# Attention kernel: four iterations written out, probs x v in two groups of four chunks per head

### What does this kernel compute?

```python
x = x + _L0_conv_ref(_gn(x), ...)      # layer 0
x = x + _L1_conv_ref(_gn(x), ...)      # layer 1
# inside a layer, with h = 8 heads of 32 channels and t = 1024 positions
attn = jnp.einsum('bhct,bhcs->bhts', q, k) * SCALE
attn = jax.nn.softmax(attn, axis=-1)
out = jnp.einsum('bhts,bhcs->bhct', attn, v)
out = _conv1x1(out.reshape(b, c, h, w), Wp, bp)
```

### What does the change do?

The hardware loop is gone: every engine's program runs through `body(i)` four times, written out, with constants in place of registers. The copies of the late weights and bias, which the loop needed, go with it. `probs` x v runs after steps 3 and 7 alone, four chunks at a time; the last chunk of a head falls into the group of the next head. The denominators stay at step 3, behind the first group. The matmuls of a projection are cut into up to three shares over consecutive steps, which keep clear of the steps of the groups where they can. VectorE's reciprocals of a head move from steps 4 and 5 to step 7, and the product and the split of the head move into the head after; the transposed maxima go to the other accumulator bank. The splits of the projections and ScalarE's normalisations are moved as the tables show.

```diff
 EARLY_AT = {
-    0: ((3, 6), (4, 0), (4, 1, 0), (4, 1, 1)),
-    1: ((4, 2), (4, 2), (4, 3, 0), (4, 3, 1)),
-    2: ((4, 4), (4, 6), (4, 7, 0), (4, 7, 1)),
-    3: ((5, 0), (5, 0), (5, 1, 0), (5, 1, 1)),
-    4: ((5, 2), (5, 4), (5, 5, 0)),
-    5: ((5, 6), (5, 6), (5, 7, 0)),
-    6: ((6, 0), (6, 2), (6, 3, 0)),
-    7: ((6, 4), (6, 4), (6, 5, 0)),
-    8: ((6, 6), (7, 0), (7, 1, 0), (7, 1, 1)),
-    9: ((7, 2), (7, 4), (7, 5, 0), (7, 5, 1)),
+    0: (((4, 0), (4, 1), (4, 2)), (4, 3, 0), (4, 3, 1)),
+    1: (((4, 4), (4, 5), (4, 6)), (4, 7, 0), (4, 7, 1)),
+    2: (((5, 0), (5, 1), (5, 2)), (5, 3, 0), (5, 3, 1)),
+    3: (((5, 4), (5, 5), (5, 6)), (5, 7, 0), (5, 7, 1)),
+    4: (((6, 0),), (6, 1, 0)),
+    5: (((6, 2),), (6, 3, 0)),
+    6: (((6, 4),), (6, 5, 0)),
+    7: (((6, 6),), (6, 7, 0)),
+    8: (((7, 0), (7, 1), (7, 2)), (7, 3, 0), (7, 3, 1)),
+    9: (((7, 4), (7, 5), (7, 6)), (7, 7, 0), (7, 7, 1)),
 }
 LATE_AT = {
-    10: ((0, 0), (0, 0), (0, 1, 0), (0, 1, 1)),
-    11: ((0, 2), (0, 4), (0, 5, 0), (0, 5, 1)),
+    10: (((0, 0), (0, 1), (0, 2)), (0, 3, 0), (0, 3, 1)),
+    11: (((0, 4), (0, 5), (0, 6)), (0, 7, 0), (0, 7, 1)),
 }
 OUT_AT = {
-    0: ((1, 0), (1, 2), (1, 3, 0)),
-    1: ((1, 4), (1, 4), (1, 5, 0)),
-    2: ((1, 6), (1, 6), (1, 7, 0)),
-    3: ((2, 0), (2, 0), (2, 1, 0)),
+    0: (((1, 1), (1, 2)), (1, 3, 1)),
+    1: (((1, 4), (1, 5), (1, 6)), (1, 7, 1)),
+    2: (((2, 0), (2, 1), (2, 2)), (2, 3, 1)),
+    3: (((2, 4), (2, 5)), (2, 6, 0)),
 }
 
 
-
-STATS_AT = {0: (1, 3, 1), 1: (1, 5, 1), 2: (1, 7, 1), 3: (2, 1, 1)}
-AGGREGATE_AT, MEAN_AT, DEVIATION_AT, SECOND_AT = (2, 2, 0), (2, 3), (2, 4, 0), (2, 4, 0)
-VARIANCE_AT, VAR_AT = (2, 5), (2, 6, 0)
-ROOT_BEFORE = (2, 5)
+STATS_AT = {0: (1, 4, 0), 1: (2, 0, 0), 2: (2, 4, 0), 3: (2, 6, 1)}
+AGGREGATE_AT, MEAN_AT, DEVIATION_AT, SECOND_AT = (2, 7, 0), (3, 0), (3, 0, 1), (3, 0, 1)
+VARIANCE_AT, VAR_AT = (3, 1), (3, 1, 1)
+ROOT_BEFORE = (3, 1)
 
 
 NORMED = [(t, u) for u in range(HALVES) for t in range(CT)]
-NORMED_AT = [((3, 0, 0), (3, 1, 0)), ((3, 1, 1), (3, 2, 0)),
-             ((3, 3, 0), (3, 4, 0)), ((3, 5, 0), (3, 6, 0))]
-LOW_AFTER = [(3, 1), (3, 2), (3, 3), (3, 4)]
-
-
-AV_AT = {1: (-2, -1), 3: (0, 1), 5: (2, 3), 7: (4, 5)}
-LEFT = 2
-FIRST_TRANSPOSE_AT = 5
-DEN_AT, TRANSPOSE_AT, EVAC_MAX_AT, INVERT_AT, NORMALIZE_AT = 3, 2, (2, 1), [(4, 0), (5, 0)], (5, 1)
-HIGH_OUT_AT, LOW_OUT_AT = (6, 0), (6, 1)
+NORMED_AT = [((3, 3, 0), (3, 3, 1)), ((3, 4, 1), (3, 5, 1)),
+             ((3, 6, 1), (3, 7, 0)), ((3, 7, 1), (4, 0, 1))]
+LOW_AFTER = [(3, 4), (3, 4), (4, 1), (4, 1)]
+
+
+AV_AT = {3: (-1, 0, 1, 2), 7: (3, 4, 5, 6)}
+LEFT = 1
+SCORE_FIRST = (0, 4)
+FIRST_TRANSPOSE_AT = 4
+DEN_AT, TRANSPOSE_AT, EVAC_MAX_AT = 3, 2, (2, 1)
+
+
+FINISH_SOON = {"invert": [(0, (4, 0)), (0, (5, 0))], "product": [(0, (5, 1))], "high": [(0, (6, 0))], "low": [(0, (6, 1))]}
+FINISH_LATER = {"invert": [(0, (7, 1)), (0, (7, 1))], "product": [(1, (0, 1))], "high": [(1, (1, 0))], "low": [(1, (1, 1))]}
...
+def finishing(what, first, last, h, where):
+
+
+    found = []
+    for back in (2, 1):
+        later, dens_in = back - 1, h - (back - 1)
+        if first and dens_in < 1:
+            continue
+        soon = dens_in == 0 or (last and dens_in == HEADS - 1)
+        found += [(back, n) for n, at in enumerate((FINISH_SOON if soon else FINISH_LATER)[what])
+                  if at == (later, where)]
+    return found
+
+
+def shares(table, where):
+
+    return [(k, n, len(steps[0])) for k, steps in table.items() for n, at in enumerate(steps[0]) if at == where]
...
-            def load_late(i, layer):
-
-                cols = slice(C + P, C + 2 * P)
-
-                sp.wait_ge(proj_mm, PROJ * i)
-                for late, parts in ((w_late_hi, ws_hi), (w_late_lo, ws_lo)):
-                    sp.dma_start(late[:, :, :].bitcast(F32),
-                                 parts[:, layer, :, cols].bitcast(F32)).then_inc(late_in, 16)
...
                     if h == 0:
                         if not first:
+                            regroup(i - 1, HEADS - 2)
                             regroup(i - 1, HEADS - 1)
-                    elif h == 2:
-
-                        regroup(i, 0)
-                        regroup(i, 1)
-                    elif h > 2:
-                        regroup(i, h - 1)
+                    elif h >= 2:
+
+                        regroup(i, h - 2)
+                        if last and h == HEADS - 1:
...
-            body(0, True, False, 0)
-            with sp.Fori(1, ITERS - 1) as i:
-                body(i, False, False, 1)
-            body(ITERS - 1, False, True, 1)
+            for i in range(ITERS):
...
                 pe.wait_ge(max_done, m + 1)
                 if prev:
                     pe.wait_ge(*prev)
+                if m >= 3:
+                    pe.wait_ge(head_done, m - 2)
                 nc.tensor.transpose(max_bank(i, h), neg_max[:, h % 2, :], idn[:, :]).then_inc(max_tr, 1)
...
                 pe.wait_ge(exp_done, UNITS * n + HALVES * (c + 1))
                 if c == 0:
 
-                    if isinstance(n, int) and n == 0:
+                    if n == 0:
                         pe.wait_ge(split_done, 6)
                     wait(pe, head_done, n - 1)
+                    if not (n == 0):
+                        pe.wait_ge(max_evac, HEADS * ITERS if n == HEADS * ITERS - 1 else n + 2)
...
+                            for back, a in finishing("invert", first, last, h, (c, u)):
+                                invert_half(*head_before(i, h, back), a)
+                            for back, _ in finishing("product", first, last, h, (c, u)):
+                                product(*head_before(i, h, back))
+                            for back, _ in finishing("low", first, last, h, (c, u)):
+                                head_out_low(*head_before(i, h, back))
...
+            def products(where, w_parts, x_parts, first, at_end, share, w_moves=False):
+
 
                 pairs = [(w_parts[0], x_parts[0])] if len(w_parts) == 1 else [
                     (w_parts[a].bitcast(F32R), x_parts[b].bitcast(F32R)) for a, b in ((0, 0), (0, 1), (1, 0))]
+                mm = None
                 for n, (w_part, x_part) in enumerate(pairs):
-                    still, moving = (x_part, w_part) if w_moves else (w_part, x_part)
-                    mm = nc.tensor.matmul(where, still, moving, start=start and n == 0,
-                                          stop=stop and n == len(pairs) - 1)
+                    if n in share:
+                        still, moving = (x_part, w_part) if w_moves else (w_part, x_part)
+                        mm = nc.tensor.matmul(where, still, moving, start=first and n == 0,
+                                              stop=at_end and n == len(pairs) - 1)
                 return mm
 
-            def project(i, k, part, layer, prev, prologue=False):
+            def share_of(n, of, total, group, size):
+
+                return [m - size * group for m in range(total * n // of, total * (n + 1) // of)
+                        if m // size == group]
...
-                            if c % 2 == 0:
+                            if c in SCORE_FIRST:
                                 score(i, h, c, u)
                             for ahead, k in max_pieces(first, h, c, u):
                                 if h + ahead < HEADS:
                                     score_for_max(i, h + ahead, k)
                                 elif not last:
                                     score_for_max(i + 1, h + ahead - HEADS, k)
-                            if c % 2 == 1:
+                            if c not in SCORE_FIRST:
...
                         if c == DEN_AT:
-                            if not (last and h == HEADS - 1) and not (first and h == 0):
-
-                                pe.wait_ge(max_evac, HEADS * i + h + 2)
                             if h > 0:
...
-            body(0, True, False, 0, 0)
-            with pe.Fori(1, ITERS - 1) as i:
-                body(i, False, False, 1, 0)
-            body(ITERS - 1, False, True, 1, 1)
+            for i in range(ITERS):
```

More of the change, by code:

```diff
@@ L137, in at_step @@
 def at_step(table, part, where):
-    return [k for k, steps in table.items() if steps[part] == where]
+    return [k for k, steps in table.items() if steps[part:part + 1] == (where,)]
+def finishing(what, first, last, h, where):
[10 more added lines that the diff above has]
+    return [(k, n, len(steps[0])) for k, steps in table.items() for n, at in enumerate(steps[0]) if at == where]
 def attention_blocks(nc, x, w, bias, group_avg, ident, out):
@@ L256, in wait @@
         def wait(eng, s, value):
-            if not isinstance(value, int) or value > 0:
+            if value > 0:
                 eng.wait_ge(s, value)
@@ L278, in max_bank @@
         def max_bank(i, h):
-            if isinstance(i, int) and i == 0 and h <= 1:
+            if i == 0 and h <= 1:
                 return misc[0:CHUNKS, 0:P]
```

(109 more changed lines are left out.)

85 lines of the change are left out of this document (36 added, 49 removed).

### Where does the old version spend its time?

One profiled execution on the slowest core, in us unless ns is written; L12 is line 12 of the kernel. 1 busy time (PEld: TensorE's weight loads), 2 busy tenths in 40 slices (PEclk: granted clock), 3 DMA queues, 4 the chain that ended last, 5 costly groups with the idle time before them and its releaser, 6 DMA issues.

```text
span 590.4 us, 12697 instructions
## 1 busy us (share of the span) xinstructions
PE 549.7 (93%) x4146; PEld 338.9 (57%) x4146; DVE 450.1 (76%) x787; ACT 347.3 (59%) x670; POOL 490.5 (83%) x238
## 2 busy tenths in 40 slices
PE   4988998999999998999997999899999999999996
PEld 4854454566665564566664565456665556555554
DVE  5587888777777897778775888687777778887534
ACT  4415557756665556756563655675666655665681
POOL 3607788998999988989998897889999998989891
PEclk9979999999999999999997999899999999999999
DMA  7630233222234322233331333321233432333002
GB/s 294 142 73 1 54 68 77 51 61 61 65 89 127 73 54 60 51 72 74 73 73 59 93 71 72 74 67 46 56 69 94 123 72 55 82 105 67 19 19 91
DMA packets 24949, 44.68 MB, mean 76 GB/s; under 512 B 5936, under 2 KB 15920, under 8 KB 24880
## 3 DMA queue, kind: packets, MB, share of 16 engines
q1 hardware_dynamic: 24784, 43.55, 29.4%
q10 hardware_dynamic: 96, 0.26, 0.2%
HBM read 4.33 MB, written 2.10 MB: 11 GB/s over the span
## 4 chain that ended last, share of the span: by engine, by line
PE 70%; DVE 17%; issue 6%; ACT 3%; POOL 2%; DMA 2%; DVEq 0%; POOLq 0%; ACTq 0%; SPq 0%
PE score_t L928 19%; PE acc L971 17%; PE score_q L945 15%; PE misc L999 10%; DVE max_part L689 8%; DVE rden L709 4%; PE acc L988 4%; POOL psums L521 2%; ACT probs L632 2%; PE acc L999 1%; DVE xs L731 1%; DVE bn L737 1%; DVE acc L717 1%; DVE qk L796 1%; PE score_t L999 1%
## 5 line engine op out<-in xcount | busy, mean ns | idle before, releaser
L689 DVE TENSOR_REDUCE max_part<-score_q 128x1 f32<-128x512 f32 x512 | 329.2, 678 | 105.9 <-PE score_q L945 103.9
L521 POOL TENSOR_TENSOR psums<-psums,probs 128x1024 f32<-128x1024 f32 x160 | 381.2, 2383 | 17.2 <-ACT probs L632 0.7
L632 ACT ACTIVATE probs<-score_t 128x512 f32<-128x512 f32 x496 | 280.6, 597 | 195.2 <-PE score_t L928 182.5
L928 PE MATMUL score_t<-q_stack,k_stack 97*128 97x512 f32 x496 | 214.1, 434 | 8.6 <-ACT probs L632 4.5
L945 PE MATMUL score_q<-k_stack,q_stack 96*128 96x512 f32 x512 | 204.5, 414 | 15.0 <-DVE max_part L689 13.4
L928 PEld LDWEIGHTS score_t<-q_stack,k_stack 97*128 97x128 f32 x496 | 93.6, 190 | 85.2 <-issue 36.7
L971 PE MATMUL acc<-probs,v_now 128*32 128x256 f32 x2048 | 138.1, 387 | 0.0
L945 PEld LDWEIGHTS score_q<-k_stack,q_stack 96*128 96x128 f32 x512 | 97.8, 192 | 48.8 <-DVE max_part L689 32.0
L521 POOL TENSOR_TENSOR psums<-probs 128x1024 f32<-128x1024 f32 x32 | 76.3, 2385 | 50.1 <-ACT probs L632 48.6
L971 PEld LDWEIGHTS acc<-probs,v_now 128*32 128x32 f32 x2048 | 53.8, 109 | 65.4 <-issue 35.8
L709 DVE RECIPROCAL rden<-acc 128x128 f32<-128x128 f32 x62 | 58.5, 946 | 11.6 <-PE acc L988 11.6
(11 more groups left out here) (139 smaller groups left out, 408.7 us busy)
## 6 DMA issues: line engine op xcount, KB each, us to landing
q_stack<-qk_hi SPq DMA_DIRECT2D x64, 128.0 KB, 2.3
k_stack<-qk_hi SPq DMA_DIRECT2D x62, 128.0 KB, 2.3
attn<-head_out SPq DMA_DIRECT2D x124, 64.0 KB, 2.1
q_stack<-qk SPq DMA_DIRECT2D x32, 128.0 KB, 2.3
k_stack<-qk SPq DMA_DIRECT2D x32, 128.0 KB, 2.4
v_now<-v_next SPq DMA_DIRECT2D x6, 512.0 KB, 3.0
xs<-in_x SPq DMA_DIRECT2D x4, 512.0 KB, 6.0
probs<-in_w SPq DMA_DIRECT2D x4, 512.0 KB, 6.0
```

The lines of the kernel that those rows point to most:

```text
L521: nc.gpsimd.tensor_tensor(total, probs[:, 0, :] if a == 1 else total, probs[:, a, :], ALU.add).then_inc(sum_done, 1)
L632: nc.scalar.activation(probs[:, c, HALF * u:HALF * u + HALF], score_bank(i, h, c, u)[:, :], ACT.Exp, scale=SCALE).then_inc(exp_done, 1)
L689: nc.vector.tensor_reduce(max_part[:, h % 2, k:k + 1], score_q[(UNITS * h + k) % MAXBANKS][:, :], AX_X, ALU.max, negate=True).then_inc(max ...
L928: nc.tensor.matmul(score_bank(i, h, c, u)[:, :], k_stack[0:SHIFT + 1, slot, P * c:P * c + P], q_stack[0:SHIFT + 1, slot, HALF * u:HALF * u ...
```

### What were the times without the change?

| what | value |
|---|---|
| time, median of 3 runs (lowest, highest) | 593.03 us (591.82, 596.15) |
| the profiled execution: its time, its span | 592.15 us, 590.4 us |
| TensorE matmul busy | 549.7 us (93%) |
| GpSimd busy | 490.5 us (83%) |
| VectorE busy | 450.1 us (76%) |
| ScalarE busy | 347.3 us (59%) |
| chain that ended last, by engine | PE 70%, DVE 17%, issue 6%, ACT 3%, POOL 2%, DMA 2% |
| DMA traffic | 44.68 MB, mean 76 GB/s |

### Faster or slower?

The kernel now needs 1.1% more time.

The changed kernel takes 601.41 us (median of 6 runs, 599.5 to 602.84) beside 593.17 us before. The ratio is 1.0112, with a 95% interval of 1.0077 to 1.0147: slower by 1.1%, where 572 us had been predicted.

A forecast was written before the change was run, and what follows sets the result against it. TensorE was taken to set the pace, busy 132.70 of 137.00 us in one looped iteration. From 593.0 us, 21 for groups and 5.7 for the loop came off and 6 was given back: 572 us, range 560 to 583.

The forecast's parts named there:

- what was given back: 6 us added back because GpSimd's sums, VectorE's maxima and ScalarE's exps may not keep TensorE's closer pace.
- the loop's term: At the loop's one jump back, unrolling removes 3.44 us without work and 2.3 of half speed, about 5.7 us.
- The price of a group: Entering and leaving a probs x v group costs 0.33 us; two instead of four in 32 heads saves 21 us.
- GpSimd: Its unchanged sums, some 125 us an iteration, would hold up denominators or exps; TensorE would need about 123 to 128.
- The rival at 601 us: Each of 32 heads waits 1.1 us for a bank, maxima or GpSimd, 35 us; over 1% slower given 0.05.

### Why was the prediction wrong?

**The main cause of the slowdown is one late projection.** The new tables move the k projection (its second half) that the next iteration's first head needs from steps 0 and 1 of head 5 to steps 4 to 7. Its rows then leave for their stack only when head 6 begins, and the row of maxima of head 6 queues behind them. TensorE stands still for 2.7 to 3.0 us in each of iterations 0 to 2, and then its clock is at 1.2 GHz for some microseconds. With only that projection and the one ahead of it moved earlier, the changed kernel took 592.24 us in place of 601.41, level with the 592.7 us of the kernel before. I had read the new tables and had not followed the projection to its transfer, nor the transfer to its queue: the prediction speaks of late head results and of banks, and not of this. This is the step that turned the sign.

**The term that failed is what was given back: 6 us set down, 35 measured.** From 593.0 us I took 21 for the groups and 5.7 for the loop, which leaves 566.3, and gave 6 back for engines that cannot follow. The 6 was worked out from no row. The kernel took 601.4 us, so 35 were given back. The late projection is 9.2 of them, and the loop's term was 0.7 too large. The other 25 are the whole 21 us of the groups and 4 more.

The sum by medians: 593.4 us before, 5.0 less for the loop (588.35), 3.9 more for the groups and all other tables (592.24), 9.2 more for the late projection (601.41). The 3.9 alone is not clear of the noise: beside the kernel before, the intervals of the two ratios (0.9877 to 0.9954 and 0.9931 to 0.9998) overlap. That the 21 us are missing is clear.

**The loop: right.** I said that writing out the one jump back saves 5.7 us, by 3.44 us of idle and 2.3 of slow clock. With the loop written out alone the kernel took 588.35 us beside 593.37, so 5.0 us, and in the traces the stretch of the head across the jump fell from 22.54 to 17.02 us.

**The price of a group: right in size, wrong in what it is worth.** I said that entering and leaving a group costs 0.33 us, and that 64 fewer entries save 21 us. The chain bears out the price: one group of 32 matmuls takes 1.86 us and two of 16 take 2.00, and one slow score tile (0.43 for 0.24) falls away. The Trainium skill states in "TensorEngine Tiling (Array Packing)", section "Key Properties", that a change of tiling mode drains TensorE; the 0.33 us at the borders of a group agree with that. But a saving of TensorE's own time is a saving of the kernel's only where TensorE would go on at once. With the late transfers cured, the kernel with long groups is at 592.24 us and the one with the loop written out and short groups at 588.35. So nothing of the 21 us was kept.

**Where the saving of the groups went.** To see it I took the starts of TensorE's matmuls in iterations 1 and 2 (16 heads) and subtracted from each distance to the next start what the matmul takes when nothing waits: 0.235 us for 512 columns, 0.12 for 256, 0.054 for one of a group or of the denominators. A few matmul records are missing, which shifts single sums by a few tenths of a microsecond. The rest, in us, for the kernel with the loop written out alone and for the changed kernel with the two projections moved earlier:

```
where the time is lost          loop written out,   long groups,
                                short groups        projections early
on the way into a group          7.0                 3.6
from a group to a score tile     8.1                 4.4
score_t to score_q              12.1                 9.1
score_q to score_t               6.4                12.2
ahead of transposed maxima       0.0                 4.8
inside groups                   -0.8                 2.8
all else                         2.4                 2.4
sum                             35.2                39.3
```

The first three lines fall by 10.1 us (part of the slow tile behind a group is in the third), and 0.66 us a head for 16 heads had been predicted, 10.6. The next three rise by 14.2. The largest is the wait of a score tile for an exp. With short groups ScalarE and VectorE had 1 us of rest after every second step. Now they have four steps in a row, and a step without a projection runs at their pace (1.19 us for ScalarE's two exps, 1.22 for VectorE's two maxima), where TensorE could do it in 0.94; then they idle while TensorE spends 2 us in a group. The product and split of a head stand a head later than before and hold the bank that the next transposed maxima need; TensorE waits about 0.2 us for it.

The slow clock is part of the second column: it can account for up to 5.1 us of these 16 heads, and for none with short groups. It is not what eats the saving, though. When VectorE's reciprocals of head 2 were put back as well, the granted clock was 1.00 throughout these 16 heads, and they still took 273.6 us against 272.3 with short groups, where 10.6 less had been predicted. That the pace of the two other engines takes it all is read from the starts and waits of these traces; no run made an exp or a maximum shorter to test it.

In head 2 of the changed kernel two reciprocals of 0.9 us in a row delay the maxima (0.87 us of wait) just before the group norm's small steps (0.56 us more), after which TensorE's clock is at its lower level. In the changed kernel's rows (PE, PEld, DVE, ACT, POOL, clock, DMA):

```profile
240.00:243.00 3.00, 2.82 (x28) 1.62 (x20) 3.00 (x6) 1.23 (x3) 2.86 (x2) 1.00 0.59 134
243.00:246.00 3.00, 1.76 (x6) 1.23 (x7) 2.96 (x11) 1.16 (x3) 0.51 (x1) 0.82 0.69 153
246.00:249.00 3.00, 3.00 (x9) 1.95 (x7) 2.80 (x7) 1.91 (x5) 1.88 (x7) 0.50 0.00 0
```

TensorE was busy for 2.82 us of the first three and 1.76 of the second, in which its clock fell (0.82), and then it ran at half speed (0.50). Over the whole program the slow clock can cost up to 22.8 us in the changed kernel (0.962 of 601.1), 15.4 with the projections early (0.974 of 592.4) and 3.5 with the loop written out alone (0.994 of 583.6).

**GpSimd: named, not the cause, but next in line.** I said that its sums, some 125 us an iteration, would hold things up, and that TensorE would need 123 to 128. The row of the kernel before gives 127.04 us for GpSimd, and 132.70 less 5.3 for the groups, so 127.4, for TensorE: the two would have been level. In the changed kernel GpSimd is busy 125.35 of 141.00 us in iteration 1, and its profile names no matmul that waits for it in iterations 0 to 2. With the late projection cured, its sums come onto the chain of waits (4.9% of it, and 8.9% with the reciprocals put back too). They cost about half a microsecond an iteration there, by the stretch from head 7 to the next head 0, and they leave little room for a further saving.

**The rival at 601 us: the right size by chance.** It let each head wait 1.1 us for banks, maxima or GpSimd. Beside the kernel with the loop written out alone, four heads of iteration 1 became shorter by 0.8 to 1.3 us, and heads 5 and 2 lost 5.6 and 2.6 us.

**What stays open.** Long groups without the new tables cost 62 us (650.66 against 588.35), spread over all heads. Which of the old places hurt most was not tried. What long groups are worth with the late transfers cured was not measured by groups alone: four short groups were tried among the new tables only while the k rows still came late, and cost 7.4 us (605.63 against 598.22), a good part of it in head 5, where TensorE waited for those rows. Nor is it settled why heads 1 and 2 of iteration 0 take 19.9 and 19.6 us. Putting the reciprocals back there changed nothing. The long groups have to do with it, since with four short groups these two heads took 16.60 and 15.87 us, but heads 3 and 5 of that iteration were longer by 3.2 and 3.5 us. In that iteration VectorE also works through extra maxima to get ahead.

### What carries over to other kernels?

When a table moves a producer, follow its result to the last reader before anything else: to the transfer, the place of that transfer in its queue, what queues behind it, and the step that reads it. One projection placed four to six steps later cost 9.2 us, and the 64 removed groups brought 7.4 us at best. And price a saving on the busiest engine at what its partners can follow: where two others run at nearly its pace, bundling its work removes the rest that they caught up in, so compare the pace of one step of each engine between two bundles, not the busy shares of the whole.

### What did the runs show of the hardware?

Short waits that come close together cost more than their length, because of the clock. From head 2 to head 3 of iteration 1 of the changed kernel TensorE was idle for 1.42 us, and its slow clock cost up to 3.37 us more (0.17 of 19.80). Behind 2.99 us of idle, and also behind waits of only 0.87 and 0.56 us, the granted clock went to 0.50 and a 512-column matmul took 0.43 in place of 0.235 us. With the wait of 0.56 us alone, once the reciprocals ahead of it were put back, the granted clock stayed at 1.00. The Trainium skill gives the two clocks of 1.2 and 2.4 GHz in "TensorE: Matmul & The Clock Gate", section "What's actually happening"; the granted clocks of 0.50 and 1.00 here agree.
